# Layer 1 of a two-layer graph network: three of 64 gathered tiles per octet become columns copied from SBUF

### What does this kernel compute?

```python
h = jnp.maximum(_layernorm(x, axis=-1), 0.0)
# layer 1
src, dst = (edge_index[0], edge_index[1])
msg_input = jnp.concatenate([h[src], h[dst], edge_feat], axis=-1)
messages = jax.nn.silu(msg_input @ W1 + b1) @ W2 + b2
agg = jax.ops.segment_sum(messages, dst, num_segments=h.shape[0])
upd_in = jnp.concatenate([h, agg], axis=-1)
h_new = jax.nn.silu(upd_in @ W3 + b3) @ W4 + b4
return h_new + h
```

### What was edited?

In octets 1 to 23 of layer 1, the last tile of chunk 4 and the last two of chunk 7 are no longer gathered. SyncE loads their 128 node numbers into a row; an engine reads 16 of them at a time into registers and copies, for each, one column of a transposed h2 that stays in SBUF. TensorE then multiplies the 128 x 128 columns by W1a on top of the products in PSUM. ScalarE makes two of the three tiles (256 columns per octet, in steps 0 to 5), VectorE one (128 columns, in steps 1 to 5). Layer 0 keeps the transposed h2 with one more copy per block, and VectorE's mix copies such tiles out of PSUM instead of adding.

```diff
+COLUMN_TILES = {4: ("act0",), 7: ("act1", "dve0")}
+ACT_FILLS = {0: ("act0", 0, 48), 1: ("act0", 48, 96), 2: ("act0", 96, 128),
+             3: ("act1", 0, 48), 4: ("act1", 48, 96), 5: ("act1", 96, 128)}
+DVE_FILLS = {1: ("dve0", 0, 32), 2: ("dve0", 32, 64), 3: ("dve0", 64, 96), 4: ("dve0", 96, 112),
+             5: ("dve0", 112, 128)}
+LOT = 16
...
+            def load_numbers(q, p, name):
+
+                chunk, tile = [(c, K - len(names) + n) for c, names in COLUMN_TILES.items()
+                               for n, other in enumerate(names) if other == name][0]
+                sp.wait_ge(columns_ready[name], done(octet_count(q, p) - 1))
+                sp.sem_inc(waited["sp"], 1)
+                sp.dma_start(numbers[name][:, :], ids[bass.ds((OCTET * p + chunk) * P, P), tile:tile + 1
+                                                      ].rearrange("p k -> k p"), allow_slow_non_contiguous=True
+                             ).then_inc(numbers_loaded[name], 16)
...
-                    for t in range(k):
+                    for t in range(gathers(layer, i, r)):
                         pool.indirect_dma_start(
...
-                nc.scalar.copy(ht_buf, ps_t).then_inc(ht_copied, 1)
+                nc.scalar.copy(ht_buf, ps_t)
+                nc.scalar.copy(h2_t[:, bass.ds(j * BN, BN)], ps_t).then_inc(ht_copied, 1)
...
+            def fill_columns(q, p, fill, lo, hi):
+
+                name, first, end = fill
+                if first + lo == 0:
+                    act.wait_ge(numbers_loaded[name], 16 * octet_count(q, p))
+                    act.sem_inc(waited["act"], 1)
+                for a in range(first + lo, min(first + hi, end), LOT):
+                    _, nodes_of = nc.values_load_multi_w_load_instructions(
+                        numbers[name][0:1, a:a + LOT], engines=(mybir.EngineType.Activation,), min_val=0,
+                        max_val=N_NODES - 1, skip_runtime_bounds_check_because="node numbers")
+                    for e, node in enumerate(nodes_of):
+                        last = nc.scalar.copy(columns[name][:, a + e:a + e + 1], h2_t[:, bass.ds(node, 1)])
+                if min(first + hi, end) == P:
+                    last.then_inc(columns_ready[name], 1)
+
+            def step(q, i, r, fill=None):
                 g = q * N_CHUNKS + RING * number(i) + r
                 silu_messages(q, i, r)
                 if following(i, r):
                     copy_turned(q, *following(i, r))
+                if fill:
+                    fill_columns(q, i[0], fill, 0, LOT)
                 copy_sums(1, g)
+                if fill:
+                    fill_columns(q, i[0], fill, LOT, P)
...
-                nc.vector.tensor_tensor(gv, gv, ps_pre[0:rows, 0:k, :], ALU.add if layer else ALU.mult
-                                        ).then_inc(mixed[layer], 1)
+                n = gathers(layer, i, r)
+                gv = gath_of(RING * i + r) if early_h else gath[0:rows, r, 0:n, :]
+                last = nc.vector.tensor_tensor(gv, gv, ps_pre[0:rows, 0:n, :], ALU.add if layer else ALU.mult)
+                if n < k:
+                    last = nc.vector.tensor_copy(gath[:, r, n:k, :], ps_pre[:, n:k, :])
+                last.then_inc(mixed[layer], 1)
...
+                            if layer and s in DVE_FILLS:
+                                fill_columns(q, p, *DVE_FILLS[s])
...
+                by_column = column_tiles(layer, i, r)
+                for name in by_column:
+                    pe.wait_ge(columns_ready[name], done(octet_count(q, i[0])))
                 for t in range(k):
...
+                        n = t - (k - len(by_column))
                         last = nc.tensor.matmul(ps_pre[0:rows, t, :], lhs[:, r, t * rows:(t + 1) * rows],
-                                                win_b[:, r, :], start=True, stop=True)
+                                                win_b[:, r, :], start=True, stop=n < 0)
+                        if n >= 0:
+                            last = nc.tensor.matmul(ps_pre[:, t, :], columns[by_column[n]][:, :], m1a_s[:, :],
+                                                    start=False, stop=True)
```

More of the change, by code:

```diff
@@ L62 @@
 HEAD_COLS = HEAD_IDS + OCTET * 2 * K
+COLUMN_TILES = {4: ("act0",), 7: ("act1", "dve0")}
[3 more added lines that the diff above has]
+             5: ("dve0", 112, 128)}
+NUMBERS_LOADED_AT = {0: "act0", 2: "act1", 3: "dve0"}
+COLUMN_NAMES = ("act0", "act1", "dve0")
+LOT = 16
 assert TAIL_K * TAIL_ROWS == TAIL and GROUPS * RING == N_CHUNKS and MIN_P * 3 == FULL
@@ L85, in gnn_kernel @@
         acc = sb("acc", [P, N_NODES + WINDOW])
-        nodes = sb("nodes", [ROWS, NODE_ROWS * HID])
+        node_rows_buf = sb("node_rows_buf", [P, NODE_ROWS * HID])
         x_block = sb("x_block", [ROWS, BT * HID])
@@ L89, in gnn_kernel @@
         ht_block = sb("ht_block", [P, BN])
+        columns = {name: sb(f"columns_{name}", [P, P]) for name in COLUMN_NAMES}
+        numbers = {name: sb(f"numbers_{name}", [1, P], I32) for name in COLUMN_NAMES}
         h_block = sb("h_block", [ROWS, BT * HID])
@@ L173, in gnn_kernel @@
         ht_buf = ht_block[:, :]
+        nodes = node_rows_buf[0:ROWS, :]
+        h2_t = node_rows_buf[:, 0:N_NODES]
         h_buf = h_block[:, :]
@@ L255, in gnn_kernel @@
         xh_in = sem("xh_in")
+        numbers_loaded = {name: sem(f"numbers_loaded_{name}") for name in COLUMN_NAMES}
+        columns_ready = {name: sem(f"columns_ready_{name}") for name in COLUMN_NAMES}
         summed = sems("summed", 2)
@@ L307, in gnn_kernel @@
         from_one = [*mixed, *acc_added, *sums_copied, turned_copied, w2_done, x2_ready, ht_copied,
-                    xh_ready, b_ready, c_ready, a_stored, b_stored, w4_done, y_ready, xh_stored, out_stored]
+                    xh_ready, b_ready, c_ready, a_stored, b_stored, w4_done, y_ready, xh_stored, out_stored,
+                    *columns_ready.values()]
         def done(n):
@@ L330, in number, with group, column_tiles, gathers @@
         def number(i):
+            if isinstance(i, tuple):
+                return 2 * i[0] + i[1]
             return GROUPS - 1 if i is LAST else i
+        def group(s, p):
+            return (p, s // RING)
+        def column_tiles(layer, i, r):
+            return COLUMN_TILES.get(i[1] * RING + r, ()) if layer and isinstance(i, tuple) else ()
+        def gathers(layer, i, r):
+            return shape_of(i, r)[0] - len(column_tiles(layer, i, r))
         def following(i, r):
@@ L337, in following @@
                 return i, r + 1
+            if isinstance(i, tuple):
+                return ((i[0], 1), 0) if i[1] == 0 else ((i[0] + 1, 0), 0)
             return None if i is LAST else (i + 1, 0)
@@ L351, in gathered_count, with octet_count @@
                 return 16 * K * (q + 1)
-            return 16 * K * (number(i) - (0 if layer else 2)) + 16 * shape_of(i, r)[0]
+            full = 16 * K * (0 if layer else -2) + 16 * shape_of(i, r)[0]
+            if layer == 0:
+                return 16 * K * number(i) + full
+            halves = [16 * len(COLUMN_TILES.get(r + h, ())) for h in (0, RING)]
+            if isinstance(i, tuple):
+                first = sum(halves[:i[1] + 1]) - sum(halves)
+                return (32 * K - sum(halves)) * i[0] + (16 * K * i[1] + full - first - sum(halves))\
+                    + sum(halves)
+            return 16 * K * number(i) + full - (sum(halves) * (OCTETS - 1) if i is LAST else 0)
+        def octet_count(q, p):
+            return q * (OCTETS - 1) + p
         block = ctx.enter_context(nc.Block())
@@ L448, in edge_sweeps, with load_step @@
                             for r in range(RING):
-                                load_chunk(layer, q, 2, r)
+                                load_chunk(layer, q, (1, 0), r)
                         with sp.If(q < 1):
                             for r in range(RING):
-                                load_chunk(layer, q, 2, r, slot_used=OCTET)
+                                load_chunk(layer, q, (1, 0), r, slot_used=OCTET)
                     else:
-                        for s in range(OCTET + RING):
+                        for s in range(OCTET):
                             load_chunk(layer, q, s // RING, s % RING)
-                    for r in range(RING):
-                        load_chunk(layer, q, 3, r)
+                    def load_step(p, s):
+                        load_chunk(layer, q, group(s, p), s % RING)
+                        if layer and s in NUMBERS_LOADED_AT:
+                            load_numbers(q, p, NUMBERS_LOADED_AT[s])
+                    for s in range(OCTET):
+                        if layer or s >= RING:
+                            load_step(1, s)
                     with sp.Fori(2, OCTETS) as p:
                         for s in range(OCTET):
-                            load_chunk(layer, q, 2 * p + s // RING, s % RING)
+                            load_step(p, s)
                             if s == RING:
```

(34 more changed lines are left out.)

### What does the profiler show before the change?

The page is one execution under the profiler, slowest core; times in us unless marked ns, Lnnn a source line. Parts: engine busy times, 40 slices in busy tenths (PEclk is TensorE's granted clock), DMA queues, the critical chain, the costliest instruction groups (busy, mean ns, idle before and its releaser), DMA issues.

```text
span 3982.1 us, 57200 instructions
## 1 busy us (share of the span) xinstructions
PE 2937.3 (74%) x17879; PEld 2658.7 (67%) x17879; DVE 1281.7 (32%) x2630; ACT 773.5 (19%) x1402; POOL 2954.5 (74%) x3143
## 2 busy tenths in 40 slices
PE   2877877887788878877857777777777777777777
PEld 2777766776677767776756666666666666666666
DVE  6433333333333333333322222222222222222222
ACT  6201100101010101010122222222222222222222
POOL 7577777777777777777657777777777777777776
PEclk9665566556655666566678888888888888888888
DMA  7122222222222222222222222222222222222222
GB/s 200 43 74 69 66 66 74 69 66 66 74 69 66 66 74 69 66 66 74 73 65 66 76 71 71 71 76 71 71 70 76 71 71 70 74 74 70 70 74 67
DMA packets 273041, 290.22 MB, mean 73 GB/s; under 512 B 119044, under 2 KB 217352, under 8 KB 271690
## 3 DMA queue, kind: packets, MB, share of 16 engines
q0 software_dynamic: 100096, 205.00, 20.3%
q1 hardware_dynamic: 158143, 65.59, 6.5%
q10 hardware_dynamic: 14765, 19.20, 1.8%
HBM read 257.47 MB, written 32.06 MB: 73 GB/s over the span
## 4 chain that ended last, share of the span: by engine, by line
POOL 69%; issue 25%; PE 2%; ACT 1%; DVE 1%; DMA 1%; POOLq 0%; ACTq 0%; SPq 0%; DVEq 0%
POOL gath L512 69%; PE psum L1136 1%; ACT nodes L580 1%; PE psum L1116 1%; DMA nodes<-in_x 1%; POOLq L543 0%; PE psum L1182 0%; DVE gath L925 0%; ACT gath L594 0%; DVE edge_stats L830 0%; DMA xh_table<-x_block 0%; POOLq L510 0%; DVE early_rows L925 0%; PE psum L1162 0%; PE psum L1159 0%
## 5 line engine op out<-in xcount | busy, mean ns | idle before, releaser
L512 POOL DMA_INDIRECT gath<-a_table,idst x1564 | 1475.6, 943 | 507.2 <-issue 476.4
L512 POOL DMA_INDIRECT gath<-h_table,idst x1500 | 1415.7, 944 | 483.5 <-issue 457.7
L1136 PE MATMUL psum<-onehot,gath 128*128 128x112 f32 x6192 | 1234.1, 382 | 424.6 <-DVE gath L925 423.7
L1136 PEld LDWEIGHTS psum<-onehot,gath 128*128 128x128 f32 x6192 | 1165.8, 290 | 459.4 <-DVE gath L925 402.5
L925 DVE TENSOR_TENSOR gath<-gath,psum 128x1024 f32<-128x1024 f32 x388 | 472.8, 1218 | 2551.3 <-DMA gath<-a_table,idst 1122.4
L1096 PE MATMUL psum<-ident_h,onehot 128*112 128x128 bf16 x1564 | 162.6, 265 | 566.2 <-DVE onehot L910 566.0
L1116 PE MATMUL psum<-w_rbf_s,lhs 6*128 6x128 f32 x3064 | 566.2, 355 | 0.0
L1116 PEld LDWEIGHTS psum<-w_rbf_s,lhs 6*128 6x128 f32 x3064 | 519.2, 260 | 33.1 <-issue 26.9
L1096 PEld LDWEIGHTS psum<-ident_h,onehot 128*112 128x112 bf16 x1564 | 135.2, 167 | 596.7 <-issue 596.7
L910 DVE TENSOR_TENSOR onehot<-rel,psum 128x896 f32<-128x896 f32 x392 | 425.4, 1085 | 14.7
L1119 PE MATMUL psum<-win_b,lhs 128*128 128x128 f32 x3128 | 415.0, 287 | 1.1 <-ACT lhs L711 1.1
(11 more groups left out here) (131 smaller groups left out, 1404.0 us busy)
## 6 DMA issues: line engine op xcount, KB each, us to landing
gath<-a_table,idst POOLq DMA_INDIRECT x1564
gath<-h_table,idst POOLq DMA_INDIRECT x1500
lhs<-in_ef SPq DMA_DIRECT2D x195, 64.0 KB, 2.1
win_b<-b_table SPq DMA_DIRECT2D x196, 56.0 KB, 1.9
idst<-in_ids SPq DMA_DIRECT2D x382, 8.0 KB
nodes<-in_x ACTq DMA_DIRECT2D x5, 1120.0 KB
h_table<-nodes ACTq DMA_DIRECT2D x5, 1120.0 KB
x_block<-in_x SPq DMA_DIRECT2D x25, 224.0 KB
```

Source lines behind the costliest of these rows:

```text
L512: pool.indirect_dma_start(out=gath[0:rows, r, t, :], out_offset=None, in_=table, in_offset=bass.IndirectOffsetOnAxis(ap=idst[0:rows, r, t: ...
L1136: last = nc.tensor.matmul(ps_sum, messages[:, t, :], onehot[0:rows, r % 2, t, :], start=(t == 0), stop=(t == k - 1))
```

### How fast was the old version?

| | before |
|---|---|
| time, median of 3 | 3991.13 us (3986.16 to 3996.25) |
| profiled execution | 3983.9 us, span 3982.1 us |
| layer 1 begins | at about 2010 us of the span |
| busy: PE, DVE, ACT, POOL | 74%, 32%, 19%, 74% |
| chain that ended last | POOL 69%, issue 25% |
| mean granted TensorE clock in layer 1 | 0.84 |

### What was predicted before the run?

Bound by GpSimd's gathers (3905 us) or, close below, a serial loop per chunk: 8 x 9.1 + 3.6 + 0.8 = 77.2 us per octet, 2.4 us less than before, 54 us in all, giving 3938 us, range 3903 to 4100.

### What happened to the run time?

Run time went down by 1.3%.

The changed kernel takes 3939.35 us (median of 4, 3930.14 to 3949.33) against 3989.99 us before (median of 4, one run more than in the table of the kernel before); the ratio is 0.9874, 95% interval 0.9859 to 0.9890. That is 50.6 us less.

A forecast was written before the change was run, and what follows sets the result against it.

The forecast's parts named there:

- both limits: Second layer: GpSimd's gather pace, 9.5 us per chunk after the change, and a serial loop per chunk needing 9.1 us.
- The gathers: GpSimd, second layer: three gathers fewer save 3.7 us per octet, 86 us over 23; kernel 3905 us if GpSimd sets pace.
- The loop without the copies: Serial loop per chunk, mix, SiLU, sums, products, mix: 9.1 us, read from mix start to the next chunk's products' end.
- the extra products: Three more products per octet in the second layer, claimed to add 0.8 us.
- ScalarE's copies: Up to 32 columns before the SiLU, 0.14 us each, 4.5 us: 0.9 us over the room, 3.6 us in four steps.
- room of 3.6 us: ScalarE, between the copy of the sums and the SiLU: 2.8 us at the loop's pace plus 0.8 us hidden lateness.
- VectorE's copies: VectorE's 32 columns per chunk, claimed to fit into its 6 us idle per chunk; no time was added for them.

### Why was the prediction right in its total and wrong in its terms?

The main cause: the kernel gained 50.6 us because GpSimd, which had set the pace of layer 1 with 64 gathers of 1.244 us per octet, issues three fewer. With these three issued again and all the rest of the change kept, the kernel took 3991.6 us against 3988.1 us before. The gain is not the 86 us that three gathers of 1.244 us over 23 octets are worth, because a second limit comes up first: the serial loop from one chunk's mix through SiLU, sums and the next chunk's products to the next mix, with the column copies in it, takes 77.6 us per octet, where the remaining gathers need 76.2 us. With eight more gathers per octet left out, the kernel with its columns took 3943.7 us (on a chip on which the kernel before took 3997.2 us) and an octet still 77.6 us; with the column copies left out instead, the kernel took 3908.0 us and an octet 76.2 us.

The prediction named both limits and said 3938 us, with an octet going from 79.6 to 77.2 us; it was 79.9 to 77.6 us and 3939.35 us. Point by point:

- **The gathers.** The prediction said that GpSimd, if it still set the pace, would end the kernel at 3905 us. Without column copies it ended at 3908.0 us, with 76.2 us per octet, 3.7 us less than the 79.9 us before. Right.
- **The loop without the copies: mis-sized.** The prediction took 9.1 us per chunk from one chunk of the timeline, and with 0.8 us for the extra products 73.6 us per octet. With the copies out and the gathers thinned to 53, so that the loop alone set the pace, an octet took 68.9 us, 8.6 us per chunk. The chunk it was read from had a sum (TensorE's 16 matmuls over its messages) of 3.16 us; in the loop alone the mean was 2.60 us, which is 4.5 us per octet, nearly the whole difference. In the kernel before 31% of such sums took about 2 us, in the loop alone 49%. One chunk was read as if all were like it.
- **ScalarE's copies: mis-sized the other way.** The prediction said 0.14 us per column and 3.6 us per octet. A column costs 0.158 us, since the load of 16 registers takes 1.02 us and not the 0.27 us of a load of one. Two lots are then 5.06 us and not 4.5 us. The prediction's room of 3.6 us was right: in the loop alone 2.9 to 3.3 us lay between the copy of the sums and the SiLU, and 0.7 to 0.8 us more of lateness stayed hidden, 3.6 to 4.0 us together. By its own reckoning the true price gives 4 x (5.06 - 3.6) = 5.8 us per octet. Put back alone into the loop of 53 gathers, ScalarE's columns added 6.8 us per octet, in four steps as the prediction said: 5.2 us by the late SiLU, most of the rest by slower sums, which the prediction did not reckon with.
- **VectorE's copies: taken for free.** The prediction said that VectorE had 6 us idle per chunk for its 32 columns. They take about 6 us, on top of 2.8 us of mix, one-hot matrix and add, 8.7 us of its own work, and the loop alone takes 8.6 us per chunk in the mean, some chunks 7.8. Put back alone into that loop they added 2.6 us per octet, and on top of ScalarE's 1.9 us. Neither engine's copies lift the loop over the gathers' pace by themselves: with VectorE's left out and ScalarE's kept, the kernel took 3909.7 us, the other way round 3907.2 us. Both together do.
- **The start of layer 1: left out.** The first mix came 9.7 us later (2034.7 for 2025.0 us). In the profiles of the eight experiment kernels, which have this change's layer 0 too, it came 5 to 18 us later. Layer 0 has one more ScalarE copy of 0.58 us per block, 25 blocks, 14.5 us in all. Whether that is the reason was not isolated: there is one profile of the kernel before, and the eight, with the same layer 0, differ by 13 us among themselves.

The terms for the loop were 4.7 us per octet too long (73.6 for 68.9) and those for the copies 5.1 us too short (3.6 for 8.7), and they cancelled. That the total came out within 2 us is luck. As an estimate, with the prediction's own loop and room and only the price of ScalarE's column put right, an octet needs 73.6 + 5.8 = 79.4 us, and next to nothing is gained. The two errors are not wholly independent, though: with all copies in the loop of 53 gathers, a sum took 2.84 us in the mean and not 2.60, so about 1.9 of the 8.7 us are slower sums, and slow sums are what the prediction had in its loop from the start.

### What carries over to other kernels?

When work is moved off the engine that sets the pace into the gaps of others, price the runner-up as a loop of its own, over many iterations, and with all the new pieces together: here either engine's copies alone were free (3908 us) and both together cost 31 us. Take the loop from many turns: one turn with a slow sum made it 9.1 us for 8.6. A gap of an engine is room only if what follows in its queue is not on the loop; the SiLU behind 32 column copies was. An experiment that thins the pace-setter, here from 61 to 53 gathers, shows costs that it otherwise hides.

### What did the runs show of the hardware?

- A load of 16 registers from SBUF took 1.02 us on ScalarE and 1.10 us on VectorE, against 0.27 us for one register on SyncE and 0.30 us on VectorE. On VectorE one instruction for 16 registers thus costs a quarter of 16 single loads (16 x 0.30 = 4.8 us, an estimate), but 3.6 times one.
- A copy of one column at a register address took 0.093 us on ScalarE and 0.115 us on VectorE, start to start, the register operation for the address (37 and 46 ns) included.
- TensorE's clock was higher where it did more in the same time: from 2200 to 3600 us the mean granted clock was 0.84 with 7477 matmuls, while the gathers set the pace, 0.85 with 7814 in the changed kernel, and 0.90 with 8792 in the loop alone (no column copies, 53 gathers). Of its two levels, 1.2 and 2.4 GHz, the upper was granted more of the time. The mean sum of a chunk was 2.9, 2.9 and 2.6 us. The Trainium skill, "TensorE: Matmul & The Clock Gate", section "What's actually happening", says that the throttled state is the default and activity lifts it; the runs agree in direction.
- Packets of the instruction queue rose from 21 to 292, and bytes from 0.16 to 2.39 MB, with the longer loop bodies. Some lots of column copies were broken by a stop, of 0.17 us on ScalarE and 0.33 us on VectorE in the chunks looked at; whether code loading is the reason was not tested.
